# Expert weight block sums in fp32: on GpSimd in place of VectorE

## The edit

The four sums of every pair are issued by GpSimd, with the same operands and the same semaphores. In a pass they stand in two places of GpSimd's program: the jobs of `j` = 0 and 1 between the gathers and the additions, the others behind the additions and the two small copies. The sums of the very first pair stand behind the first gathers.

```diff
-        def weight_sums(dve, e, i):
-            pair_staged(dve, e, i)
+        def weight_sums(pool, e, i):
+            pair_staged(pool, e, i)
...
-            dve.tensor_tensor(w_sum[:, 0, :], a21, a22, ALU.add).then_inc(w_sums.sem, 1)
...
+            pool.tensor_tensor(w_sum[:, 0, :], a21, a22, ALU.add).then_inc(w_sums.sem, 1)
+            pool.tensor_tensor(w_sum[:, 2, :], a11, a21, ALU.subtract).then_inc(w_sums.sem, 1)
+            wait(pool, w_sums, e, 4 * i + 1)
+            pool.tensor_tensor(w_sum[:, 1, :], w_sum[:, 0, :], a11, ALU.subtract).then_inc(w_sums.sem, 1)
+            wait(pool, w_sums, e, 4 * i + 3)
+            pool.tensor_tensor(w_sum[:, 3, :], a12, w_sum[:, 1, :], ALU.subtract).then_inc(w_sums.sem, 1)
...
                     y_evacuate(dve, p - 1, 1 - k, range(2, Q))
-                if job:
-                    weight_sums(dve, *job[0:2])
...
             if not is_last(p):
                 gathers(pool, *following(p, e, k))
+            jobs = [pair_at(p, e, k, j) for j in range(PAIRS)]
+            for job in jobs[0:2]:
+                if job:
+                    weight_sums(pool, *job[0:2])
             if not is_first(p):
                 additions(pool, p - 1, e if k == 1 else e - 1, 1 - k)
             pool.tensor_copy(give[:, k, :], column(e, k, 0))
             pool.tensor_copy(share[:, k, :], column(e, k, 1)).then_inc(give_done.sem, 1)
+            for job in jobs[2:]:
+                if job:
+                    weight_sums(pool, *job[0:2])
...
             def _(dve):
-                weight_sums(dve, 0, 0)
                 weight_lo_plain(dve, 0, 0)
...
                 gathers(pool, 0, 0, 0)
+                weight_sums(pool, 0, 0)
                 run(pool, pool_pass)
```

More of the change, by code:

```diff
@@ L1885, in pair_staged @@
                 wait(eng, stage_in[c % 4], e, c // 4 + 1)
-        def weight_sums(dve, e, i):
-            pair_staged(dve, e, i)
+        def weight_sums(pool, e, i):
+            pair_staged(pool, e, i)
             if i >= 1:
-                wait(dve, w_lo, e, i)
+                wait(pool, w_lo, e, i)
             elif not (isinstance(e, int) and e == 0):
-                wait(dve, w_lo, e - 1, PAIRS)
+                wait(pool, w_lo, e - 1, PAIRS)
             a11, a12, a21, a22 = staged(i, 0)[:, 0:2 * P], staged(i, 0)[:, 2 * P:E], staged(i, 1)[:, 0:2 * P], staged(i, 1)[:, 2 * P:E]
-            dve.tensor_tensor(w_sum[:, 0, :], a21, a22, ALU.add).then_inc(w_sums.sem, 1)
[L1895 to L1899, removed]
+            pool.tensor_tensor(w_sum[:, 0, :], a21, a22, ALU.add).then_inc(w_sums.sem, 1)
[4 more added lines that the diff above has]
+            pool.tensor_tensor(w_sum[:, 3, :], a12, w_sum[:, 1, :], ALU.subtract).then_inc(w_sums.sem, 1)
         def sums_of(ap):
```

## What the kernel has to compute

```python
NUM_EXPERTS, TOP_K = 8, 2          # 4096 tokens, hidden 512, ffn 2048, capacity 512

def _dispatch_compute(xf, top_expert, w1, w2, capacity):
    ...
    xe = jnp.where(valid[..., None], xf[tok_idx], 0.0)
    h = jax.nn.gelu(jnp.einsum('ech,ehf->ecf', xe, w1), approximate=True)
    ye = jnp.einsum('ecf,efh->ech', h, w2)
    ...
    out = jnp.zeros((tokens + 1, hs), xf.dtype).at[tok_safe.reshape(-1)].add(ye.reshape(-1, hs))
    return out[:tokens]
...
for k in range(TOP_K):
    y = _dispatch_compute(xf, top_experts[:, k].astype(jnp.int32), w1, w2, capacity)
    out = out + y * expert_weights[:, k][:, None]
```

## Baseline

| what | value |
|---|---|
| median of 3 runs | 3097.94 us (3097.66 to 3098.14) |
| profiled execution | 3094.6 us, span 3092.5 us, granted clock 0.978 |
| TensorE matmul busy | 2907.5 us, 94% |
| VectorE busy | 1917.0 us, 62% |
| ScalarE busy | 1228.2 us, 40% |
| GpSimd busy | 854.8 us, 28% |

### Its profile

The page is one execution under the profiler, slowest core; times in us unless marked ns, Lnnn a source line. Parts: engine busy times, 40 slices in busy tenths (PEclk is TensorE's granted clock), DMA queues, the critical chain, the costliest instruction groups (busy, mean ns, idle before and its releaser), DMA issues. The chain is left out here.

```text
span 3092.5 us, 50880 instructions
## 1 busy us (share of the span) xinstructions
PE 2907.5 (94%) x18388; PEld 1729.8 (56%) x18388; DVE 1917.0 (62%) x4287; ACT 1228.2 (40%) x2451; POOL 854.8 (28%) x1028
## 2 busy tenths in 40 slices
PE   6999999986999999999999499999999999999998
PEld 3444544443555555555555266666666666666665
DVE  6555665554556557557557576767676767676763
ACT  5343334433433333333333254444454445444442
POOL 2444443332224334334334301111111111111100
PEclk9999999998999999999999699999999999999999
DMA  4000100000423223222222332323231323222311
GB/s 165 28 15 40 42 36 33 14 14 31 178 78 97 70 79 98 68 78 98 68 78 81 101 109 66 93 67 94 69 86 46 93 66 86 62 78 69 88 36 14
DMA packets 72406, 217.87 MB, mean 70 GB/s; under 512 B 14048, under 2 KB 14896, under 8 KB 67472
## 3 DMA queue, kind: packets, MB, share of 16 engines
q1 hardware_dynamic: 36240, 124.62, 11.3%
q0 software_dynamic: 26752, 73.83, 9.9%
q10 hardware_dynamic: 9216, 16.78, 1.4%
HBM read 175.30 MB, written 42.34 MB: 70 GB/s over the span
## 5 line engine op out<-in xcount | busy, mean ns | idle before, releaser
L2041 PE MATMUL e_bank<-e_w,e_hh 128*128 128x512 f16 x3072 | 725.7, 379 | 2.8 <-DVE e_ys L2141 2.4
L1997 PE MATMUL e_bank<-e_xs,e_w 128*128 128x256 f16 x5376 | 655.1, 274 | 25.6 <-DVE e_pre L2170 11.6
L1997 PEld LDWEIGHTS e_bank<-e_xs,e_w 128*128 128x128 f16 x5376 | 526.1, 98 | 162.9 <-issue 15.4
L2041 PEld LDWEIGHTS e_bank<-e_w,e_hh 128*128 128x128 f16 x3072 | 299.6, 98 | 286.3 <-issue 4.3
L881 POOL TENSOR_TENSOR c_acc<-c_acc,c_lagged 128x448 f32<-128x448 f32 (+6 forms) x224 | 171.3, 765 | 118.6 <-DVE c_lagged L777 103.4
L2129 DVE CAST e_hh<-e_hf 128x512 f16<-128x512 f32 x256 | 109.4, 427 | 148.7 <-ACT e_hf L2099 100.0
L86 PE MATMUL a_bank<-a_ct,a_wq 128*128 128x512 f16 x768 | 177.1, 395 | 11.4 <-DMA a_ct<-cond_t 10.9
L2131 DVE TENSOR_TENSOR e_hh<-e_hf,e_hh 128x512 f16<-128x512 f32 x256 | 177.3, 693 | 8.8
L2185 POOL TENSOR_TENSOR e_dummy<-e_dummy 128x1 f32<-128x1 f32 x84 | 49.1, 584 | 468.0 <-DVE e_ys L2141 466.6
L86 PE MATMUL a_bank<-a_wk,a_ct 128*128 128x512 f16 x768 | 176.1, 379 | 0.0
L86 PE MATMUL a_bank<-a_wv,a_ct 128*128 128x512 f16 x768 | 175.9, 379 | 0.0
(11 more groups left out here) (280 smaller groups left out, 5125.8 us busy)
## 6 DMA issues: line engine op xcount, KB each, us to landing
e_stage<-in_experts_dram SPq DMA_DIRECT2D x128, 512.0 KB, 4.2
c_xt_in<-in_x_t_dram SPq DMA_DIRECT2D x8, 1024.0 KB, 7.6
c_x_in<-in_x_dram SPq DMA_DIRECT2D x8, 1024.0 KB, 5.1
cond_t<-c_prod_h SPq DMA_DIRECT2D x8, 1024.0 KB, 3.8
a_ct<-cond_t SPq DMA_DIRECT2D x32, 256.0 KB, 3.6
a_xr<-in_x_dram SPq DMA_DIRECT2D x32, 256.0 KB, 3.4
out_dram<-a_xo ACTq DMA_DIRECT2D x32, 256.0 KB, 2.0
tokens<-a_y ACTq DMA_DIRECT2D x32, 256.0 KB, 2.0
```

The costliest lines, as they stand in the source:

```text
L1997: last = pe.matmul(out, w1[:, j, a, c, w, :], xs[:, k, b, c, x, :], start=(start and n == 0), stop=(n == 5), skip_group_check=not start)
L2041: last = pe.matmul(bank[4 + q][:], hh[:, f % 4, a, q * P:q * P + P], w2[:, f, w, :], start=(f == 0 and i == 0), stop=(f == FC - 1 and i == 2))
```

## Timing with the edit

The kernel now needs 0.57% more time.

The changed kernel takes 3114.39 us (median of 4 runs, 3114.13 to 3114.54) against 3097.8 us for the kernel before on the same chip: 1.0057 times as long, 95% interval 1.004 to 1.0074. It is slower by about 17 us, outside the predicted range and on the other side of the forecast.

The account below looks back on a forecast made before the run. The prediction took TensorE to bound the expert phase; gains of 6 us (k = 0 passes) and 2 us (first pass) against a 2.5 us loss at the start gave -5.5 us, so 3092.5 us, range 3086 to 3101.

Parts of the forecast that it names:

- What moves away is nearly all slack on VectorE: Expert phase: roughly 107 us of VectorE sums move away, nearly all slack; only what ends a TensorE wait can be gained.
- The 0.86 us wait in each pass with k = 0 goes, 6 us: At j = 1, without 1.7 us of sums ahead of `e_pre`, TensorE's 0.86 us wait goes: seven passes, 6 us gained.
- Another 2 us in the first pass: End of the first pass, where VectorE also makes the token sums: an estimated further gain of 2 us.
- The start loses 2.5 us: Expert phase start: first sums stand behind the last gather, so ScalarE's last token copy and everything behind move about 2.5 us.
- Elsewhere the sums come early enough for ScalarE: Behind the additions, sums begin at about 2122 us and end near 2126, about when ScalarE asks for them; no loss.
- The sum itself: Whole kernel: the forecast's terms added up, -6 - 2 + 2.5 = -5.5 us, giving 3092.5 us.
- The way to the other side that was named: k = 0 passes: sums over 1.3 us behind indirect DMAs delay Gelu; start loses 5 us; about 3103 us; slower: chance 0.18.

## Review

### Why the prediction was wrong

The prediction was 3092.5 us, from a gain of 6 us in passes with k = 0, a gain of 2 us in the first pass and a loss of 2.5 us at the start; the kernel took 3114.39 us. The main cause of the slowdown is that GpSimd's fp32 sums for one pair of weight chunks (pair 3) run beside VectorE's first two token sums, which add up token blocks, in seven of the 16 passes and hold them up (in each pass one of 0.68 us became 2.9 to 3.0 us). TensorE then waits about 2.2 us in each, 15.2 us in all, for `e_pre`, the VectorE addition that stands behind them, and runs at its lower clock behind three of these waits, for another 5 us. With nothing but these seven groups of sums moved later, the kernel took 3094.06 us, as long as the kernel before (ratio 1.0001, 0.9991 to 1.001); with seven groups of unneeded sums added at the same place, the kernel before took 3112.98 us (ratio 1.0055, 1.0037 to 1.0073).

- *What moves away is nearly all slack on VectorE.* Right: 256 sums of 0.42 us left VectorE, and only 6.1 us of TensorE's waits after 1880 us went with them.
- *The 0.86 us wait in each pass with k = 0 goes, 6 us.* Right: with each sum cut down to two of its 256 columns in the same places, TensorE no longer waits for `e_pre` after 1880 us, and the kernel is faster than before (ratio 0.9971).
- *Another 2 us in the first pass.* Missed: at the end of that pass the moved sums met the token sums there (1.21 and 1.10 us instead of 0.69), and TensorE's two waits for `e_pre` came to 1.6 us instead of 1.7. With the sums cut down to two columns 1.3 us of waits did go.
- *The start loses 2.5 us.* Mis-sized: ScalarE's wait of 5.8 us for the first sums delayed the first product by 1.4 us. Then the sums of pair 1 held up two of VectorE's subtractions (2.96 and 1.20 us instead of 0.73 and 0.68) and TensorE waited 2.0 us, which the prediction did not have, so that the first product of pair 1 came 3.75 us late. That 2.4 us of it were left at the first evacuation, close to the 2.5, is luck: thirty matmuls happened to run 1.2 us faster, at a granted clock of 0.65 instead of 0.52.
- *Elsewhere the sums come early enough for ScalarE.* Right: it waited for them once in 64 times, at the start.
- *The sum itself.* This is the step at which the prediction failed. It priced the sums on GpSimd by their length and by who waits for their results, and took VectorE's remaining instructions at their old durations. The missing term is VectorE held up by GpSimd: 15.2 us at the token sums, 3.7 us more at the evacuations of the second layer's results, 2 us at the start, and some 5 us of lower clock behind the waits of the token sums.
- *The way to the other side that was named*, sums stretched behind indirect DMAs that make ScalarE late, did not happen: behind the additions of a pass with k = 0 the records of the first three sums show 1.20 to 1.24 us, not over 1.3, with one sum begun every 0.69 us, and ScalarE did not wait for them.

The expert phase of the trace before does not show this term, since GpSimd hardly computed there, but the first phase does, once clearly: a VectorE multiplication of two SBUF operands, 0.69 us in the median of 32, took 2.19 us beside a long subtraction of GpSimd and ended 0.55 us behind it (start, us, engine, instruction, idle before):

```profile
390.27 4.07 POOL L890 TENSOR_TENSOR c_x_h<-c_xt_in,c_x_h 128x2048 f16<-128x2048 f32 x1 [11.63 <-ACT c_x_h L582]
392.70 2.19 DVE L806 TENSOR_TENSOR c_y_sb<-c_soma,c_y_sb 128x512 f32<-128x512 f32 x1 [3.58 <-ACT c_y_sb L667]
```

The Trainium skill states it, in "SBUF — State Buffer", section "Who interferes with whom": a VectorE instruction with two SBUF inputs contends with a GpSimd instruction that reads SBUF. The traces agree: the token sum with two SBUF operands went from 0.68 to 2.93 us. By the same section a VectorE instruction with at most one SBUF input, outside the two-port modes, is free of it. The traces agree here too: the addition with one operand in PSUM took 0.42 us beside the sums, as ever. A single SBUF operand was no safeguard for every instruction, though: seven casts from SBUF to SBUF took 1.31 to 1.35 us beside the sums instead of 0.43.

### What to carry to other kernels

Work that moves to GpSimd is paid for on VectorE when both read SBUF at once: list the VectorE instructions that will run beside it, and ask which of them read two SBUF operands, or cast from SBUF to SBUF, and stand in front of something TensorE waits for. A trace of the unchanged kernel can show the hold already, in an instruction that takes far longer than the median of its group. A few such meetings decide: 7 of 64 groups of sums cost what the whole change cost, and one wait that put them some 6 us later, behind the token sums, took it back. To test such a suspicion, add the work to the unchanged kernel with results that nobody needs.

### What the runs showed of the hardware that was not expected

VectorE was held even where its instruction began first, and for more than one GpSimd instruction: the token sum that began at 2246.60 us ended at 2249.53, behind three GpSimd sums that began from 2246.87 on. It seems to have come through in the gap of about 0.08 us in which GpSimd waited for a semaphore before its fourth sum, since that sum took 1.06 us instead of 0.72. The Trainium skill's page "SBUF — State Buffer", section "SBUF: two separate sides", has whichever of the two starts first keep the port pair for the whole instruction while the other fully blocks. By the starts in this trace the later instruction had it, and three in a row kept it; why is not shown.

A wait of TensorE of 2.2 us cost more than itself in three places of seven: the granted clock read 0.65 of full speed over 1920.8 to 1923.0 us and 0.50 over 2416.4 to 2419.0 us, and the 42 matmuls behind the wait took 1.7 us longer in each of the three. Behind the other four waits (three of 2.2 us, one of 1.7) it stayed at 1.00. With the unneeded sums added to the kernel before it was three places of seven as well; what decides it stays open.
